# Moving the routing-weight product of the experts from after the value product to before it

**Trace summary.** The page is one execution under the profiler, slowest core; times in us unless marked ns, Lnnn a source line. Parts: engine busy times, 40 slices in busy tenths (PEclk is TensorE's granted clock), DMA queues, the critical chain, the costliest instruction groups (busy, mean ns, idle before and its releaser), DMA issues. The chain is left out here.

```text
span 657.4 us, 7948 instructions
## 1 busy us (share of the span) xinstructions
PE 567.5 (86%) x2712; PEld 246.4 (37%) x2712; DVE 485.3 (74%) x747; ACT 328.4 (50%) x485; POOL 293.9 (45%) x249
## 2 busy tenths in 40 slices
PE   3998069999999999999999764799999999999985
PEld 2532023332333233333333222355655555555442
DVE  6383638999899989998999578256677676766731
ACT  2537468563656576666661110311265655555563
POOL 2000027997889889897989750065500000000000
PEclk9997568998999999999999977799999999999999
DMA  8122753345424352524221114122201110111000
GB/s 279 58 69 82 246 203 112 129 144 160 132 93 161 127 171 84 190 102 156 82 96 49 37 47 150 42 97 98 97 28 48 34 59 26 50 43 49 3 18 17
DMA packets 42921, 63.59 MB, mean 97 GB/s; under 512 B 4857, under 2 KB 20129, under 8 KB 42497
## 3 DMA queue, kind: packets, MB, share of 16 engines
q1 hardware_dynamic: 42720, 62.98, 29.0%
q0 software_dynamic: 160, 0.10, 0.1%
HBM read 50.94 MB, written 11.93 MB: 96 GB/s over the span
## 5 line engine op out<-in xcount | busy, mean ns | idle before, releaser
L771 POOL TENSOR_TENSOR hC<-h,c_rep 128x1024 f32<-128x1024 f32 x64 | 150.9, 2358 | 100.8 <-DVE h L754 99.4
L754 DVE TENSOR_TENSOR_SCAN h<-dA,bank 128x1024 f32<-128x1024 f32 x64 | 146.3, 2286 | 2.1
L1443 DVE TENSOR_REDUCE rowmax<-bank 128x1 f32<-128x384 f32 (+3 forms) x176 | 107.6, 637 | 43.9 <-PE bank L1090 43.8
L672 ACT ACTIVATE dA<-delta_rep,A 128x512 f32<-128x512 f32 (+1 forms) x128 | 81.7, 710 | 27.5 <-DVE h L754 27.3
L1303 ACT ACTIVATE probs<-bank 128x896 f32<-128x896 f32 x64 | 58.7, 917 | 64.8 <-PE bank L1135 64.4
L777 POOL TENSOR_TENSOR weighted<-hidden,w_rep 128x512 f32<-128x512 f32 x64 | 81.2, 1270 | 20.5 <-PE bank L611 19.6
L979 POOL COPY v_aug<-v_all 128x32 f32<-128x32 f32 x64 | 10.5, 209 | 157.4 <-PE bank L1153 157.4
L746 DVE TENSOR_TENSOR bank<-du_rep,bank 128x1024 f32<-128x1024 f32 x64 | 78.2, 1223 | 2.0 <-issue 2.0
L682 ACT ACTIVATE silu_g<-bank 128x512 f32<-128x512 f32 x68 | 39.9, 597 | 78.6 <-PE bank L589 78.2
L598 PE MATMUL bank<-xnP,gate_v 128*128 128x512 f32 x128 | 69.2, 622 | 6.3 <-DVE hidden L734 5.8
L611 PE MATMUL bank<-weighted,down 128*128 128x512 f32 x128 | 68.7, 619 | 0.0
(11 more groups left out here) (182 smaller groups left out, 769.5 us busy)
## 6 DMA issues: line engine op xcount, KB each, us to landing
w_rep<-comb_dram SPq DMA_DIRECT2D x64, 256.0 KB, 3.2
delta_rep<-delta_dram SPq DMA_DIRECT2D x32, 256.0 KB, 3.8
du_rep<-du_dram SPq DMA_DIRECT2D x32, 256.0 KB, 3.4
c_rep<-c_dram SPq DMA_DIRECT2D x16, 256.0 KB, 3.3
q_rows<-q_stack SPq DMA_DIRECT2D x16, 192.0 KB, 2.6
k_rows<-k_stack SPq DMA_DIRECT2D x16, 192.0 KB, 3.0
delta_dram<-delta SPq DMA_DIRECT2D x3, 512.0 KB, 6.7
du_dram<-du SPq DMA_DIRECT2D x3, 512.0 KB, 7.4
```

The costliest lines, as they stand in the source:

```text
L672: ins = nc.scalar.activation(dA[:, n % A_SLOTS, g, g:], delta_rep[:, r % REP_SLOTS, g, g:], ACT.Exp, scale=scale)
L754: nc.vector.tensor_tensor_scan(row(h[:, n % 2]), row(dA[:, n % A_SLOTS]), row(bank[:, DBU:DBU + 2, :]), 0.0, ALU.mult, ALU.add).then_inc(s ...
L771: nc.gpsimd.tensor_tensor(hC[:, n % C_SLOTS], h[:, n % 2], c_rep[:, q, :].unsqueeze(1).to_broadcast([P, 2, SEQ]), ALU.mult).then_inc(hC_do ...
L1443: nc.vector.reduce_max(rowmax[:, i, heads[0]:heads[-1] + 1], src, AX_X).then_inc(max_done, 1)
```

**Old kernel.**

| what | value |
|---|---|
| median of the runs | 655.42 us |
| lowest and highest run | 654.9 us, 658.17 us |
| the profiled execution's own time | 659.24 us |
| its span | 657.4 us |
| mean granted TensorE clock | 0.946 |
| PE busy | 567.5 us, 86% of the span |
| DVE busy | 485.3 us, 74% |
| ACT busy | 328.4 us, 50% |
| POOL busy | 293.9 us, 45% |

**Computes.**

```python
# scan (mamba branch), states N = 16, inner width 256
deltaA = exp(delta[..., None] * A)
dBu = delta[..., None] * Bm[:, :, None, :] * u[..., None]
h = dA_t * h + dBu_t                       # for every time step t
y_t = einsum('bdn,bn->bd', h, C_t)
y = (ys + u * D) * silu(res)

# experts (32 of width 64, 4 chosen for each token) and a shared one of width 128
value, g = split(x @ gate_w[e])
out += combine[:, e:e+1] * ((silu(g) * value) @ down_w[e])
shared = (silu(g_s) * value_s) @ shared_down_w
```

**Change tried.** GpSimd no longer multiplies the hidden rows. Instead it multiplies silu of the gate with the routing weight (`gate_w`), one period ahead, before that period's `hC`. VectorE multiplies this with the value product, and the result goes straight to the down product. PE runs the down product of one unit back in place of two; in the first period of a later batch it runs the last two of the batch before. The shared expert goes as before.

```diff
--- before.py
+++ after.py
@@ -514,15 +514,15 @@
     h = sb("h", [P, 2, 2, SEQ])
     hC = sb("hC", [P, C_SLOTS, 2, SEQ])
     silu_g = sb("silu_g", [P, G_SLOTS, SEQ])
+    gate_w = sb("gate_w2", [P, 2, SEQ])
     hidden = sb("hidden", [P, 2, SEQ])
     hidden_shared = sb("hidden_shared", [P, SEQ])
-    weighted = sb("weighted", [P, 2, SEQ])
 
     B_ready, g_ready, v_ready, down_done, sums_done = (sem(n) for n in (
         "B_ready", "g_ready", "v_ready", "down_done", "sums_done"))
     dA_ready, silu_ready, out_kept, y_kept = (sem(n) for n in ("dA_ready", "silu_ready", "out_kept", "y_kept"))
     zero_set, dBu_done, scan_done, hidden_done = (sem(n) for n in ("zero_set", "dBu_done", "scan_done", "hidden_done"))
-    hC_done, weighted_done, y_done = (sem(n) for n in ("hC_done", "weighted_done", "y_done"))
+    hC_done, gate_w_done, y_done = (sem(n) for n in ("hC_done", "gate_w_done", "y_done"))
     block = ctx.enter_context(nc.Block())
 
     def unit(n):
@@ -557,7 +557,7 @@
             if n % 8 == 0:
                 next_du(n // 8 * 2 + 2)
             if n + W_SLOTS - 1 < NN:
-                sp.wait_ge(weighted_done, n)
+                sp.wait_ge(gate_w_done, n)
                 load_weights(sp, T, n + W_SLOTS - 1)
             b, past = (n - 11) // N, (n - 11) % N
             if n >= 11 and past % 2 == 0 and past < 2 * QUADS and b + 1 < BATCH:
@@ -601,12 +601,8 @@
             b, i = x // M, x % M
             if i == 0 and b > 0:
                 pe.wait_ge(out_kept, b)
-            if i < SHARED:
-                pe.wait_ge(weighted_done, b * N + i + 1)
-                src = weighted[:, i % 2, :]
-            else:
-                pe.wait_ge(hidden_done, x + 1)
-                src = hidden_shared[:]
+            pe.wait_ge(hidden_done, x + 1)
+            src = hidden[:, i % 2, :] if i < SHARED else hidden_shared[:]
             w = T["down"][:, i, :] if i < SHARED else T["shared_down"][:]
             nc.tensor.matmul(bank[:, O_BANK, :], w, src, start=(i == 0), stop=(i == SHARED)).then_inc(down_done, 1)
 
@@ -646,16 +642,15 @@
                     gate(x + 5)
             if n % 2 == 1:
                 sums((n - 3) // 2)
-            if i >= 2:
+            if i >= 1:
+                down(x - 1)
+            elif b > 0:
                 down(x - 2)
-            elif b > 0:
-                down(x - 3)
-                if i == 1:
-                    down(x - 2)
+                down(x - 1)
             value(x + 2 if i == N - 1 else x + 1)
         last = BATCH * M - 1
         sums(NN // 2 - 1)
-        for x in range(last - 2, last + 1):
+        for x in range(last - 1, last + 1):
             down(x)
 
     @block.scalar
@@ -722,16 +717,17 @@
         def expert_hidden(x):
             b, i = x // M, x % M
             dve.wait_ge(v_ready, x + 1)
-            dve.wait_ge(silu_ready, x + 1)
             if i == SHARED:
+                dve.wait_ge(silu_ready, x + 1)
                 if b > 0:
                     dve.wait_ge(down_done, b * M)
-                dst = hidden_shared[:]
+                src, dst = silu_g[:, x % G_SLOTS, :], hidden_shared[:]
             else:
+                dve.wait_ge(gate_w_done, b * N + i + 1)
                 if b * N + i >= 2:
-                    dve.wait_ge(weighted_done, b * N + i - 1)
-                dst = hidden[:, i % 2, :]
-            nc.vector.tensor_tensor(dst, silu_g[:, x % G_SLOTS, :], bank[:, V_BANK, :], ALU.mult).then_inc(hidden_done, 1)
+                    dve.wait_ge(down_done, unit(b * N + i - 2) + 1)
+                src, dst = gate_w[:, i % 2, :], hidden[:, i % 2, :]
+            nc.vector.tensor_tensor(dst, src, bank[:, V_BANK, :], ALU.mult).then_inc(hidden_done, 1)
 
         nc.vector.memset(dA[:, :, 1, 0:1], 0.0).then_inc(zero_set, 1)
         dve.wait_ge(zero_set, 1)
@@ -762,20 +758,27 @@
             y = u[:, x // 2, x % 2, :]
             nc.gpsimd.tensor_tensor(y, y, sres[:, x // 2, x % 2, :], ALU.mult).then_inc(y_done, 1)
 
+        def weigh(n):
+            if n >= NN:
+                return
+            x = unit(n)
+            pool.wait_ge(silu_ready, x + 1)
+            pool.wait_ge(T["w_in"][n % W_SLOTS], 16 * (n // W_SLOTS + 1))
+            if n >= 2:
+                pool.wait_ge(hidden_done, unit(n - 2) + 1)
+            nc.gpsimd.tensor_tensor(gate_w[:, n % N % 2, :], silu_g[:, x % G_SLOTS, :], w_rep[:, n % W_SLOTS, :],
+                                    ALU.mult).then_inc(gate_w_done, 1)
+
+        weigh(0)
         for n in range(NN):
-            b, i, q, x = n // N, n % N, n % 8 // 2, unit(n)
+            b, q = n // N, n % 8 // 2
+            weigh(n + 1)
             pool.wait_ge(scan_done, n + 1)
             pool.wait_ge(T["c_in"][q], 16 * (b + 1))
             if n >= C_SLOTS:
                 pool.wait_ge(sums_done, (n - C_SLOTS) // 2 + 1)
             nc.gpsimd.tensor_tensor(hC[:, n % C_SLOTS], h[:, n % 2],
                                     c_rep[:, q, :].unsqueeze(1).to_broadcast([P, 2, SEQ]), ALU.mult).then_inc(hC_done, 1)
-            pool.wait_ge(hidden_done, x + 1)
-            pool.wait_ge(T["w_in"][n % W_SLOTS], 16 * (n // W_SLOTS + 1))
-            if n >= 2:
-                pool.wait_ge(down_done, unit(n - 2) + 1)
-            nc.gpsimd.tensor_tensor(weighted[:, i % 2, :], hidden[:, i % 2, :], w_rep[:, n % W_SLOTS, :],
-                                    ALU.mult).then_inc(weighted_done, 1)
             if n % 8 == 2 and n > 2:
                 gated(n // 8 - 1)
         gated(NX - 1)
```

**After the run.**

| what | before | after |
|---|---|---|
| median | 655.16 us (4 runs) | 664.21 us (4 runs) |
| lowest and highest | 653.32 us, 658.17 us | 662.78 us, 665.24 us |
| profiled execution's time, span | 659.24 us, 657.4 us | 663.97 us, 662.1 us |
| mean granted TensorE clock | 0.946 | 0.949 |

The account below looks back on a forecast made before the run. The prediction took VectorE to set the scan stage's pace, its three operations following each other every 4.04 us. Its terms summed as 655.4 + 1.3 + 5.2 - 0.9 = 661.0 us, range 657.2 to 664.0 us.

Parts of the forecast that it names:

- Nothing is gained in the steady part: Scan stage between boundaries: GpSimd's 19.6 us of waiting for the down product go, but that wait never reaches VectorE; gain zero.
- The start costs 1.3 us: Start of the scan stage: GpSimd's 1.27 us product now stands between silu and the first hidden product; +1.3 us.
- the end gives back 0.9 us: End of the scan stage: one down product fewer stands before the last copy; -0.9 us.
- Each of three batch boundaries costs 1.75 us: After each boundary the earlier down product waits for ScalarE's output bank copy, making the value product 1.75 us late; +5.2 us.
- The strongest way to end not slower: At boundaries: two earlier downs let TensorE catch up, each costing 0.5 us; 657.3 us in all; chance of within 0.5%: 0.21.

**Why the prediction was right, and too small.**

The forecast was slower by 5.8 us, to 661.0 us in a range of 657.2 to 664.0 us; the kernel went from 655.16 us to 664.21 us, 9 us slower. The direction and the mechanism were right, one term was half its size, and the measured median lies 0.2 us above the range's upper end.

- *Nothing is gained in the steady part*: right. GpSimd's wait of 19.6 us for the down product vanished, but GpSimd then waited about 24 us longer before its product with C instead, and VectorE's steps between boundaries kept their 4.04 us. GpSimd was not what VectorE waited for.
- *The start costs 1.3 us, the end gives back 0.9 us*: right. VectorE's first wait grew from 2.58 us to 3.92 us, and the stretch from the last hidden product to the last copy fell from 7.01 us to 6.16 us.
- *Each of three batch boundaries costs 1.75 us, since TensorE waits for ScalarE's copy and nothing absorbs it; +5.2 us*: this is the step that was too small. The wait itself came out as said: with TensorE kept busy by two useless products during the same wait, a boundary took 18.77 us (from VectorE's hidden product at the boundary to the fourth one after it) against 16.97 us in the kernel before, +1.80 us. But in the changed kernel TensorE stands idle for 2.00 us, the granted clock then falls to 0.50 (1.2 GHz) for a while, and the down, value and gate products behind it take longer; a boundary took 20.47 us, +3.50 us. The sum had priced those products at the full clock: the row of the value product, 1.02 us before, became 1.92 us. Three boundaries cost 10.5 us and not 5.2 us.
- *The strongest way to end not slower, that TensorE catches up and a boundary costs 0.5 us*: it did not happen. TensorE has no idle time between the wait and the late hidden product, nor in the same stretch of the kernel before, so it could not catch up.
- By the predicted terms with the boundary corrected, 10.5 + 1.3 - 0.9 gives +10.9 us; measured were 9 us, with an interval of 5.8 to 11.5 us, and 7.3 us against the median of 25 later executions of the kernel before (656.9 us). The rest is open. In the profiled execution of before, VectorE waited 1.0 us and 1.6 us longer for TensorE at two other places than in the one after, at one of them behind a clock of 0.62, and outside the stage the one after was 3.6 us shorter; how much of either stands in the medians is not measured, nor why they came.

The main cause, shown by a run: the new batch's first down product was moved ahead of a value product that VectorE waits for, and has to wait for ScalarE's copy of the output bank. With only ScalarE's copy moved ahead of two decays, and all the rest of the change in place, the kernel took 655.47 us in place of 664.21 us, 0.9972 (0.9949 to 0.9995) of the kernel before in place of 1.0132. With only the earlier downs and a wait for that copy put into the kernel before, it became slower, 1.0064 (1.0033 to 1.0094). About half of each boundary's 3.50 us is the wait (1.80 us) and half the low clock behind it (1.70 us): with TensorE kept busy during the wait the clock stayed at 1.00 and the kernel took 661.29 us.

Why the value product could not pass the waiting down product: the rows show it behind the down product at every boundary, though the hidden product that it waits for had ended at 240.83 us (240.17 + 0.66) at the second boundary, 3.16 us before the value product started at 243.99 us. The Trainium skill, PSUM — Partial Sum Buffer, section Engine vs sequencer instructions, says that matmuls start and complete in program order; the trace agrees, the value product starting 1.30 us after the down product that waited 2.00 us.

On the clock: at this boundary it stood at 1.00 up to the end of the idle 2.00 us and at 0.73, 0.50 and 0.77 in the three stretches behind it. In the mean of the 5.2 us behind the wait it was 0.67, there and at the next boundary (two windows of the kernel after):

```profile
242.70:247.90 5.20, 5.20 (x8) 2.21 (x9) 3.52 (x4) 1.83 (x2) 4.74 (x3) 0.67 0.74 252
...
314.80:320.00 5.20, 5.17 (x8) 2.22 (x9) 3.10 (x3) 1.87 (x2) 4.74 (x4) 0.67 0.39 145
```

The Trainium skill, TensorE: Matmul & The Clock Gate, section What's actually happening, says that the clock is set by how busy TensorE has been recently; the trace agrees in direction, since with the same wait filled with products the clock stayed at 1.00. It leaves the rest open: the idle time alone does not tell whether the clock falls (see the last section).

**What to carry to other kernels.**

When an instruction is issued earlier on an in-order engine, look up every semaphore that it waits for, not only the one whose producer was sped up; here the down product no longer waited for GpSimd, but came in front of a copy that ScalarE does late, and held up the product behind it. Where an engine has no slack from there to the next place at which the pacing engine waits, the whole wait reaches the end, and on TensorE an idle gap can cost as much again by the clock behind it (here 1.70 us behind a wait of 1.80 us), so price the products behind a new gap at both clock levels. The remedy is then to look at the producer: moving one copy of 0.59 us ahead of two decays gave back all that the change had cost.

**What the runs showed of the hardware that was not expected.**

Each of the three idle times of TensorE of 2.00 us in the changed kernel was followed by a granted clock of 0.50, at the second boundary after 4.6 us in which TensorE had been busy throughout at 1.00. The three idle times of 1.19 to 1.20 us, in the kernel before with only the earlier downs and a wait for the copy put in, were each followed by 1.00. The slow stretch cost 1.70 us for each boundary, nearly as much as the wait itself.

The length of the idle time alone does not decide it. In the kernel before the clock fell to 0.62 from 159.60 us to 164.10 us, with TensorE busy for the whole 4.50 us. Just ahead of it TensorE had waited for VectorE, as it does at the end of every batch:

```profile
155.59 1.13 PE L598 MATMUL bank<-xnP,gate_v 128*128 128x512 f32 x2 [0.33 <-DVE hidden L734]
...
157.49 1.13 PE L598 MATMUL bank<-xnP,shared_gate 128*128 128x512 f32 x2 [0.78 <-DVE hidden L734]
```

Behind the same two waits at the next two batch ends (0.33 us and 0.78 us at 225.84 us and 227.75 us, and again at 294.50 us and 296.40 us) the clock stayed at 1.00. Why it falls at one and not at the others is left open.
